# Fewer attention operations ahead of the routed tiles, late jobs in six pieces of psum, and fetches by counted tiles with sums on GpSimd

### Which function is being tuned?

```python
xn = _layernorm(x, axis=-1)
x = x + _L0_attn_ref(xn, ...) + _L0_ffn_ref(xn, ...)

# attention: tok = xn as (2, 16384, 16); two branches of 8 channels, windows of 8 tokens
qkv = (tok @ qkv_w).reshape(B, -1, 3, C)
attn = softmax(q * scale @ k.T); out = attn @ v + depthwise_conv3(v) + bias
att = concatenate([x1, x2], axis=-1) @ proj_w + proj_b
normed = (att - mu) * rsqrt(var + EPS) * ln_w + ln_b
tok = tok + normed

# experts: 2048 tokens, 16 experts, the best 6 of each token, H = 256, I = 176
for e in range(E):
    inter = silu(hs @ gate_proj[e].T) * (hs @ up_proj[e].T)
    out = out + comb[:, e:e + 1] * (inter @ down_proj[e].T)
out = out + (silu(hs @ shared_gate.T) * (hs @ shared_up.T)) @ shared_down.T   # width 352
```

### What does the change do?

- Front: 8 in place of 12 attention operations beside the shared experts' units, one at a time and half of them between the product of a unit (mult) and its low part (lo); 3 in place of 4 beside the late jobs. 11 in place of 16 stand ahead of the tile loop in all, and the steps behind the attention move 3 tiles later. The copy in_hi of the units from 8 on is made ahead of the next silu.
- The late jobs use six pieces of psum in place of four; three in place of two run ahead of the last down; VectorE takes 6 of the 16 stores in place of 4.
- The projection weights are computed one operation a tile from tile 48 on, and no longer ahead of tile 0.
- The last tile that each column needs is computed from its slots (latest_slots, column_needs), and GpSimd waits for that many results. Results are stored in xs_dram, over the rows of the tile.
- GpSimd adds the first 12 fetches (columns 0 to 5) itself; VectorE adds the other 30.

```diff
-AHEAD = 16
+AHEAD = 11
...
+HI_FIRST = 8
+
 FIRST_JOBS = 3
 
-LAST_FIRST = range(EARLY_JOBS, EARLY_JOBS + 2)
+
+LAST_FIRST = range(EARLY_JOBS, EARLY_JOBS + 3)
+LATE_BANKS = (0, 1, 2, 3, 4, 5, 0, 1, 2, 3, 4, 5, 0, 1, 4, 5)
...
-HEADS_PLAN = {7: 4, 8: 4, 9: 2, 10: 1, 11: 1}
+
+HEADS_FIRST = {7: 1, 8: 1, 9: 1, 10: 1}
+HEADS_PLAN = {6: 1, 7: 1, 10: 1, 11: 1}
+
+HEADS_JOBS = 3
...
-           62: ((2, 0),), 63: ((2, 1),), 64: ((2, 2),), 65: ((2, 3),), 81: ((3, 0), (3, 1)), 82: ((3, 2), (3, 3))}
+           65: ((2, 0),), 66: ((2, 1),), 67: ((2, 2),), 68: ((2, 3),), 84: ((3, 0), (3, 1)), 85: ((3, 2), (3, 3))}
 TRANSPOSES_AT = {50: (0,), 51: (1,), 52: (2,), 53: (3,), 54: (4,), 55: (5,), 56: (6,), 57: (7,),
-                 84: (8, 9), 85: (10, 11), 86: (12, 13), 87: (14, 15)}
-XN_AT = 84
+                 87: (8, 9), 88: (10, 11), 89: (12, 13), 90: (14, 15)}
+
+WEIGHTS_AT = 48
+XN_AT = 87
 
 XN_OUT_AT = 32
 
 ZEROS_AT = 6
 ZT = 3
-PROJECTIONS_AT = {88 + j: (j,) for j in range(8)}
-NORM_AT = 97
+PROJECTIONS_AT = {91 + j: (j,) for j in range(8)}
+NORM_AT = 100
...
+OWN = 2 * TOP
 FEW, PLACES = 4, 7
 ADD_AT = {}
-for _n in range(24):
-    ADD_AT.setdefault(76 + 14 * _n // 9, []).append(_n)
+for _n in range(3 * TOP):
+    ADD_AT.setdefault(83 + 14 * _n // 9 if _n < 2 * TOP else 92 + _n, []).append(OWN + _n)
+NEEDS_AT = 34
 
 
 def place_of(n):
 
-    return n % FEW if n < 2 * FEW else n % PLACES
+    return n % FEW if n < OWN + FEW else (FEW + n - OWN - FEW) % PLACES
...
-    return n >= EARLY_JOBS and n % 4 == 3
+    return n >= EARLY_JOBS and n % 3 == 1
...
-            return (misc[1][:, :], misc[0][:, :], ps_y[:, 0:2 * H], ps_y[:, 2 * H:4 * H])[n % 4]
+            return (misc[1][:, :], misc[0][:, :], guA[0][:, :], guB[0][:, :], ps_y[:, 0:2 * H], ps_y[:, 2 * H:4 * H]
+                    )[LATE_BANKS[n - EARLY_JOBS]]
...
-                sp.dma_start(y_dram[t * P:(t + 1) * P, :], y_s[:, t % YRING, :]).then_inc(put[t % YRING], 16)
+                sp.dma_start(xs_dram[t * P:(t + 1) * P, 0:H], y_s[:, t % YRING, :]).then_inc(put[t % YRING], 16)
...
-            def stored(c):
-
-                for i in range(YRING):
-                    pool.wait_ge(put[i], 16 * len(range(i, DONE[c], YRING)))
-
+
+            def stored(first, last):
+
+                for c in range(first, last):
+                    need = pool.value_load(needs[0:1, c:c + 1], min_val=YRING + 1, max_val=NT + YRING)
+                    pool.wait_ge(needs_ok, 1)
+
+                    pool.wait_ge(y_sb, need)
+
+            def add_own(n):
+
+                first, last, _ = FETCHES[n]
+                acc = yacc[:, first * H:last * H]
+                pool.wait_ge(got[place_of(n)], 16 * fetched(n))
+                if n:
+                    pool.wait_ge(own_added, n)
+                nc.gpsimd.tensor_tensor(acc, acc, places[place_of(n)][:, 0:(last - first) * H], ALU.add).then_inc(own_added, 1)
+
+
+            pool.wait_ge(y_ok, NBLK)
+            pool.wait_ge(needs_ok, 1)
             for n, (first, last, k) in enumerate(FETCHES):
-                if k == 0 and first in DONE:
-                    stored(first)
-                if before_at(n) is not None:
-
-                    pool.wait_ge(added, before_at(n) + 1)
-                elif n >= FEW:
-                    pool.wait_ge(att_ok, 2 * B)
+                if k == 0:
+                    stored(first, last)
+                before = before_at(n)
+                if before is None:
+                    if n >= FEW:
+                        pool.wait_ge(att_ok, 2 * B)
+                elif before < OWN:
+                    pool.wait_ge(own_added, before + 1)
+                else:
+                    pool.wait_ge(added, before - OWN + 1)
                 for c in range(first, last):
                     o, there = c * KEEP + k, (c - first) * H
-                    nc.gpsimd.indirect_dma_start(places[place_of(n)][:, there:there + H], None,
-                                                 y_dram[0:DONE[max(d for d in DONE if d <= first)] * P, :],
+                    nc.gpsimd.indirect_dma_start(places[place_of(n)][:, there:there + H], None, xs_dram,
                                                  bass.IndirectOffsetOnAxis(slot_i[:, o:o + 1], 0)).then_inc(got[place_of(n)], 16)
+                if 2 <= n < OWN + 2:
+                    add_own(n - 2)
...
-                if u >= UNITS - 2:
+                if u >= HI_FIRST:
                     hi(u - 1)
                 silu(u)
-                if 0 < u < UNITS - 2:
+                if 0 < u < HI_FIRST:
...
+            for t in range(NT - YRING, NT):
+                act.wait_ge(put[t % YRING], 16 * (t // YRING + 1))
+                act.wait_ge(y_sb, t + YRING)
+                nc.scalar.activation(idle[:, :], lane_f[:, :], ACT.Copy).then_inc(y_sb, 1)
...
+                if FIRST_JOBS <= n <= EARLY_JOBS:
+                    pe.wait_ge(qkv_ok, n if n > FIRST_JOBS else 1)
+                elif n > EARLY_JOBS:
+                    late = LATE_BANKS[n - EARLY_JOBS]
+                    if bank_before(n) is not None:
+                        taken(bank_before(n))
+                    elif late == 1:
+
+                        pe.wait_ge(rows_ok, 2)
+                    elif late < 4:
+
+                        pe.wait_ge(m_ok, UNITS - 1)
                     else:
-                        pe.wait_ge(qkv_ok, before + 1 - max(before + 1 - EARLY_JOBS, 0) // 4)
+
+                        pe.wait_ge(y_ok, NBLK)
...
+            def latest_slots():
+
+
+                pe.wait_ge(latest_ok, 1)
+                nc.tensor.transpose(misc[0][0:TOK, 0:P], latest[:, :], ident[:, :]).then_inc(latest_ps, 1)
+
+            def columns_needed():
+
+                pe.wait_ge(until_ok, 1)
+                nc.tensor.transpose(misc[0][0:1, P:P + TOK], until, ident[0:TOK, 0:TOK]).then_inc(until_ps, 1)
...
+                if t == NEEDS_AT - 2:
+                    latest_slots()
+                if t == NEEDS_AT + 6:
+                    columns_needed()
                 for j in TRANSPOSES_AT.get(t, ()):
+                    if j == 0:
+                        pe.wait_ge(needs_ok, 1)
...
             def projection_weights():
 
-                for a, part in enumerate((cst[:, C_PROJ:C_PROJ + C], row[:, R_PB:R_PB + C])):
-                    mean = stats[:, 0, a:a + 1]
+                mean = scratch[:, 0:1]
+                for part in (cst[:, C_PROJ:C_PROJ + C], row[:, R_PB:R_PB + C]):
                     settle()
                     do(nc.vector.tensor_reduce(mean, part, AX.X, ALU.add))
+                    yield
                     settle()
                     do(nc.vector.tensor_scalar(mean, mean, 1.0 / C, None, ALU.mult))
+                    yield
                     settle()
                     do(nc.vector.tensor_scalar(part, part, mean, None, ALU.subtract))
+                    yield
                 tt(pblk[:, :].rearrange("p (j c) -> p j c", c=C),
                    cst[:, C_PROJ:C_PROJ + C].unsqueeze(1).to_broadcast([P, WIN, C]),
                    mask8[:, :].unsqueeze(2).to_broadcast([P, WIN, C]), ALU.mult)
+                yield
...
+                nc.vector.tensor_copy(latest[:, :], area(EIGHT, KEEP * TOK).rearrange("p (c k) -> p c k", k=KEEP)[:, :, 0]
+                                      ).then_inc(latest_ok, 1)
...
+            def column_needs():
+
+
+                dve.wait_ge(latest_ps, 1)
+                do(nc.vector.tensor_reduce(until, misc[0][0:TOK, 0:P], AX.X, ALU.max))
+                yield
+                settle()
+                do(nc.vector.tensor_scalar(until_i[:, :], until, -1.0, None, ALU.add))
+                yield
+                settle()
+                do(nc.vector.tensor_scalar(until_i[:, :], until_i[:, :], 7, None, ALU.logical_shift_right))
+                yield
+                settle()
+                nc.vector.tensor_scalar(until, until_i[:, :], YRING + 1.0, None, ALU.add).then_inc(until_ok, 1)
+                for _ in range(5):
+                    yield
+                dve.wait_ge(until_ps, 1)
+                nc.vector.tensor_copy(needs[:, :], misc[0][0:1, P:P + TOK]).then_inc(needs_ok, 1)
...
+                for _ in range(HEADS_FIRST.get(u, 0)):
+                    next(heads)
...
+            dve.wait_ge(rows_ok, 2)
+            first_weights = tile_weights(0)
             y_sum(NBLK - 1)
 
 
             zeros_left(dve)
-            for i in range(EARLY_JOBS // 4):
-                qkv_store(EARLY_JOBS + 4 * i + 3)
-                next(heads)
-            assert AHEAD == sum(HEADS_PLAN.values()) + EARLY_JOBS // 4
-
-            dve.wait_ge(qkv_ps, QKV_JOBS)
-            projection_weights()
+            for i, n in enumerate(VECTOR_JOBS):
+                qkv_store(n)
+                if i < HEADS_JOBS:
+                    next(heads)
+            assert AHEAD == sum(HEADS_FIRST.values()) + sum(HEADS_PLAN.values()) + HEADS_JOBS
+            weights = projection_weights()
             late = normalise()
```

(77 more changed lines are left out.)

### What did one profiled run look like?

How to read it: one execution, slowest core, us unless ns; L and a number is a source line. 1 busy time by engine, 2 the same in 40 slices (tenths; PEclk the granted TensorE clock), 3 DMA queues, 4 the chain that set the end, 5 groups by cost and what they waited for, 6 DMA issues and landing times.

```text
span 476.1 us, 7330 instructions
## 1 busy us (share of the span) xinstructions
PE 410.8 (86%) x1981; PEld 319.5 (67%) x1981; DVE 358.7 (75%) x582; ACT 227.9 (48%) x614; POOL 228.7 (48%) x221
## 2 busy tenths in 40 slices
PE   6399987895787999999999899999999999999600
PEld 6398876774684777777777577776767777677400
DVE  1637873148858999999999999999994255589951
ACT  3352433311264554565457766566547744654300
POOL 2430137458553777787200000000787777778772
PEclk9557998799988999999999999999999999999955
DMA  7999962654572666666783333333666996566573
GB/s 174 310 352 367 413 246 105 210 190 149 204 243 75 189 210 198 202 195 209 225 215 104 92 104 103 107 111 104 191 171 199 268 261 179 172 200 178 155 222 88
DMA packets 65957, 91.55 MB, mean 192 GB/s; under 512 B 8448, under 2 KB 57344, under 8 KB 65664
## 3 DMA queue, kind: packets, MB, share of 16 engines
q1 hardware_dynamic: 54144, 63.02, 43.1%
q0 software_dynamic: 9216, 25.96, 17.8%
q10 hardware_dynamic: 2560, 2.10, 1.8%
HBM read 43.48 MB, written 47.57 MB: 191 GB/s over the span
## 4 chain that ended last, share of the span: by engine, by line
PE 67%; DVE 18%; issue 5%; ACT 3%; DMA 2%; SPq 2%; POOL 1%; DVEq 1%; POOLq 0%; ACTq 0%
PE gate L929 25%; PE ps_y L952 18%; PE ps_y L945 5%; PE up L919 4%; PE misc L795 3%; DVE prod L1027 3%; PE misc L824 2%; PE ps_y L884 2%; PE misc L979 2%; DVE sc L1027 2%; DVE yacc L1520 2%; DMA yacc<-x 2%; PE gate L862 2%; SPq L404 1%; PE ps_y L824 1%
## 5 line engine op out<-in xcount | busy, mean ns | idle before, releaser
L929 PE MATMUL gate<-wrec,xgT 128*128 x444 | 152.0, 465 | 5.2 <-DVE inter_s L1438 4.4
L564 POOL DMA_INDIRECT xs_dram<-xrow,slot_i x96 | 107.5, 1120 | 63.8 <-DMA xs_dram<-xrow,slot_i 28.4
L952 PE MATMUL ps_y<-wrec,interT 88*128 x444 | 114.3, 380 | 0.1
L584 POOL DMA_INDIRECT gat<-y_dram,slot_i x50 | 55.9, 1119 | 117.2 <-DMA y_dram<-y_s 101.5
L929 PEld LDWEIGHTS gate<-wrec,xgT 128*128 128x128 f32 x444 | 76.2, 191 | 30.7 <-issue 7.1
L952 PEld LDWEIGHTS ps_y<-wrec,interT 88*128 88x128 f32 x444 | 75.5, 190 | 6.7 <-issue 0.6
L1438 DVE SCALAR_TENSOR_TENSOR inter_s<-gate,xg,gate_s 128x176 f32<-128x176 f32 x111 | 43.5, 392 | 35.4 <-ACT gate_s L689 31.3
L689 ACT ACTIVATE gate_s<-gate 128x176 f32<-128x176 f32 x111 | 35.2, 317 | 68.2 <-PE gate L929 68.0
L709 ACT ACTIVATE y_s<-ps_y 128x256 f32<-128x256 f32 x108 | 41.4, 383 | 50.4 <-PE ps_y L952 49.9
L945 PEld LDWEIGHTS ps_y<-ident,inter_s 128*88 128x88 f32 x222 | 26.9, 123 | 36.4 <-issue 20.0
L945 PE MATMUL ps_y<-ident,inter_s 128*88 128x128 f32 x222 | 42.8, 275 | 3.8 <-ACT y_s L709 2.0
(11 more groups left out here) (200 smaller groups left out, 658.5 us busy)
## 6 DMA issues: line engine op xcount, KB each, us to landing
xg<-xs_dram SPq DMA_DIRECT2D x111, 136.0 KB, 2.6
y_dram<-y_s SPq DMA_DIRECT2D x111, 128.0 KB, 1.9
xs_dram<-zrow SPq DMA_DIRECT2D x1, 9384.0 KB, 35.1
wrec<-wexp SPq DMA_DIRECT2D x14, 608.0 KB, 15.4
xs_dram<-zrow SPq DMA_DIRECT2D x14, 408.0 KB, 3.6
xn_dram<-xrow SPq DMA_DIRECT2D x8, 256.0 KB, 3.2
qkv<-xn_dram SPq DMA_DIRECT2D x8, 256.0 KB
xs_dram<-xrow,slot_i POOLq DMA_INDIRECT x96, 2.8
```

The lines of the kernel that those rows point to most:

```text
L564: nc.gpsimd.indirect_dma_start(xs_dram[0:DONE[max(d for d in DONE if d <= c)] * P, :], bass.IndirectOffsetOnAxis(slot_i[:, o:o + 1], 0), x ...
L584: nc.gpsimd.indirect_dma_start(places[place_of(n)][:, there:there + H], None, y_dram[0:DONE[max(d for d in DONE if d <= first)] * P, :], b ...
L929: last = nc.tensor.matmul(guA[t % 2][:, 0:2 * I], xgT[:, t % 2, k * P:(k + 1) * P], wrec[:, bass.ds(record + k * 2 * I, 2 * I)], start=(k ...
L952: last = nc.tensor.matmul(ps_y[:, t % 2 * 2 * H:t % 2 * 2 * H + H], interT[:, t % 2, k * P:(k + 1) * P], wrec[0:HALF, bass.ds(record + KT ...
```

### What were the times without the change?

| | before |
|---|---|
| median of 3 runs | 474.46 us (472.95 to 479.66) |
| profiled execution | 477.88 us, span 476.1 us |
| TensorE busy, weight loads | 410.8 us (86%), 319.5 us |
| VectorE busy | 358.7 us (75%) |
| ScalarE busy | 227.9 us (48%) |
| GpSimd busy | 228.7 us (48%) |
| granted TensorE clock, mean | 0.924 |
| the chain that ended last | PE 67%, DVE 18%, issue 5%, ACT 3%, DMA 2% |

### Did it help?

Run time went up by 2.2%.

The changed kernel takes 487.56 us (median of 10 runs, 482.67 to 493.8), the kernel before 475.37 us (10 runs beside them). The ratio is 1.0215, interval 1.0159 to 1.0271: slower by some 2%, between 1.6 and 2.7%. The profiled execution has a span of 484.7 us against 476.1.

A forecast was written before the change was run, and what follows sets the result against it. VectorE was taken to pace the front and fill the tile loop, with GpSimd's one-by-one fetches at the end. 7 + 1.5 + 3.3 - 3 + 8 = about 17 us off 474.5 gave 458 us, range 451 to 467.

The forecast's parts named there:

- with 36 of the 96 column fetches done early ... and twelve sums taken off VectorE: Behind the tile loop: with counted tiles too, the last fetches should be issued soon after the last tile; 8 us.
- The front: Before the first routed product: 7 us from fewer attention operations, 1.5 from more psum pieces, 3.3 from an earlier first product.
- "Up to 3 us" given back in the loop: In the tile loop: weights and counting, some 4 us of small operations on nearly full VectorE, can cost up to 3 us.
- "to tiles with room": In the tile loop: the five attention operations are moved to tiles with room; no cost was given for them.
- The end: Behind the last tile: last fetches issued sooner, with three more normalisation pieces left there; 8 us taken as gain.
- The strongest way to no gain: Moved operations and GpSimd's sums hold up VectorE 10 us or more, end unmoved: about 477 us; slower by over 2% 0.03.

### Why was the prediction wrong?

Forecast were 458 us and a chance of 3% for slower; measured were 487.56 us, 2.15% over the kernel before.

- **The main cause of the measured outcome is GpSimd's twelve sums.** With each of them cut from 768 to 8 elements a lane, and all else left, the kernel took 468.33 us, 19.2 us less and 1.6% below the kernel before. They cost twice. They stand in GpSimd's queue at 1.83 us each (the median) between the fetches, so VectorE, which takes its work in order, waits 28.5 us at its first five sums, and the tiles' products and TensorE stand behind them (from 363 to 400 us VectorE is busy 7.5 us and TensorE 23.7); and they slow the attention operations on VectorE beside them by 9.3 us. Of the time that came back with the short sums 12.5 us came before tile 83 and 9.4 us behind it. With the slots of VectorE's first twelve sums moved to tiles 89 to 100 in place of 83 to 100, and nothing else, the kernel took 475.42 us. With both edits it took 460.18 us.
- **The step that failed: "with 36 of the 96 column fetches done early ... and twelve sums taken off VectorE".** The sums were counted as relief for VectorE (12 of 0.95 us) and given no price on GpSimd; the forecast's sum has no term for them. The first fetch is issued at 300.3, and the three that VectorE's first sum needs come behind 36 others and ten sums: VectorE is there at 363.5 and gets them at 376.75. Only the start of that queue was early. Added up, GpSimd's queue shows it: 39 fetches of 1.25 us, as the profile before had them (0.95 and a gap of 0.30), and ten sums of 1.83 us are 67 us, from the start at 300.3 to 367, behind the 363.5 at which VectorE comes to its sum; measured were 74.7 us to the end of the 39th. Even the fetches alone are too late for the sum at tile 83: with the sums cut short VectorE still waited 6.9 us there. The Trainium skill ("GPSIMD Engine Reference", 4.1 Engine selection) calls elementwise operations with two inputs about 2x slower on GpSimd than on VectorE; this trace agrees, with 1.83 us against 0.95 us for the same 128x768 sum.
- **The front, forecast at about 12 us by the first routed product, brought 15.3 us.** The first routed product is 19.25 us earlier, but 3.9 of these were there already at the product of the eighth unit (102.03, now 98.12), ahead of which next to nothing was changed; other executions had that product up to 2 us later than before, with the new front, or 3 us earlier, with the old one. From that product to the last sum of the shared experts it is 9.6 us shorter, against 7 forecast, and from there to the first routed product 5.8 us, against 4.8. The mechanism was right: TensorE is busy 25.56 us of the 27 from 105 to 132 us, where it was 17.08. Which part of the front's change brought how much was not tested.
- **"Up to 3 us" given back in the loop, for the small operations put off, was mis-sized.** By tile 83 all 19.25 us are gone. With GpSimd's sums cut short 7.3 us are given back up to there (17.5 ahead at tile 0, 10.2 at tile 83), the work put off; the other 12.5 us fit the slowing by GpSimd's sums, 9.3 us, and TensorE's longer waits for a tile, 4.3 us against 0.7. Those waits change from run to run: they were 7.0 us with short and late sums and 4.2 us with late sums alone. One of them follows the scatters: in the changed kernel a scatter that a tile load waits for lands at 161.3 us, and the tiles, started earlier, catch up with it. The five attention operations, moved "to tiles with room", had been put at nothing; five of about 1.2 us are some 6 us on a VectorE that is busy 97.96 of 100 us.
- **The end, forecast at 8 us, measured 8.5 us**: from the last product to the end of the span 31.8 us before and 23.3 us after. This isn't luck of one trace: all six kernels with the new fetches take 21.7 to 23.4 us there, whenever their loop ends.
- **The parts were added as if they were independent, and they are not.** With the new front over the old fetches, VectorE's sums three tiles later, the kernel took 477.56 us, 2.5 us more than the kernel before beside it, though its last product is 9.5 us earlier. The end of the kernel before is set by GpSimd, 96 column fetches in a row from 332.81 to 466.57 us. With the new front they started 7.6 us earlier, but stood 5.36 us until VectorE's first sum freed a place, as that sum came at the same time as before (345.98 against 346.68), and the last fetch was at 465.88. So with the sums in these slots the forecast's 11.8 us of front less 3 weren't to be had over the old fetches. Over the new fetches without their sums the front and the later sums together are worth 12.2 us (472.36 to 460.18).
- **The strongest way to no gain was named rightly and priced too low.** It had VectorE held up by 10 us or more, with GpSimd's sums beside it, and the end unmoved, 477 us; and it took 7 us for the front where the forecast's own sum had 11.8. The way from the first tile's product to the last's grew by 36.4 us (19.8 + 16.6), and the end became 8.5 us shorter. Its mechanism, GpSimd's sums beside the moved operations, was one of the two costs; the fetches that wait behind those sums were in no path that the prediction named.

With both costs taken out the kernel is at 460.18 us, near the forecast 458, though TensorE still waits 7.0 us for loaded tiles in it. That is the sum of what was forecast, but not a proof of each term; and that kernel leaves out most of twelve sums, which somebody must do. What VectorE would pay for them (12 x 0.95 = 11.4 us, as an estimate) wasn't tried.

### What carries over to other kernels?

When work is moved to an engine that also issues transfers, write out its queue, start, each entry, and the time at which the first entry that another engine needs comes through; an operation moved "off" a full engine may only move in front of what that engine waits for. An engine that takes its work in order, as VectorE does here, should come to a sum only when its fetch has landed: the later slots alone were worth 12 us. And before a saving in an early stage is counted, look for the queue that ends last, as GpSimd's did, and for every event that it waits for; the stage pays only as far as all of them come earlier.

### What did the runs show of the hardware that was not expected?

GpSimd's sum of two tensors in SBUF and VectorE's operation on two such tensors hardly overlap: 2.52 us for a product that takes 1.21 us alone, beside a sum of 1.97 us. The Trainium skill ("GPSIMD Engine Reference", 1. Specifications) states that the SBUF interfaces are shared with VectorE, with contention for instructions of it that have two SBUF inputs. The trace agrees: the mean over the 32 products of one group, some of them beside a sum, is 1410 ns with the full sums and 1217 ns with the short ones. VectorE's reductions, which have one input, were not slowed so. In the timelines after, of VectorE and of GpSimd, a reduction beside a full sum:

```profile
318.85 1.95 DVE L1488 TENSOR_REDUCE mx<-sc 128x128 f32<-128x1024 f32 x1
```
```profile
319.46 1.83 POOL L616 TENSOR_TENSOR yacc<-yacc,gat 128x768 f32<-128x768 f32 x1
```

The same reduction takes 1.88 to 1.93 us in the kernel before, where GpSimd has no sums; a second one beside a sum, at 331.83, also took 1.95 us.

It may also go the other way. GpSimd's issue of three fetches with a short sum took 5.3 us while VectorE was full and 3.86 us once it wasn't. That VectorE is the reason was not tested by itself; the two stretches differ in other things, too.
